# Exponentials of two head groups in one ScalarE instruction over two neighbouring PSUM banks

## The chip, the cores and the metric

The kernel runs on one core of one Trainium2 chip. The metric is the device time of one execution in microseconds (us); the time before is a median of three runs. The profile and the trace are of one further execution of the same kernel.

## The reference

Two transformer layers over 16 sequences of 512 tokens of width 128, in float32. Only what bears on the change is shown. In the first layer each sequence passes a global causal attention, then a local one (a band of 32 tokens), each with 16 heads of width 8 and 4 key/value heads, and beside them a mixture of 8 experts (two chosen for each token) and a shared one. The second layer has one attention head of width 128 and another mixture of experts.

```python
def sdpa(q, k, v, mask):
    scores = jnp.einsum('bhqd,bhkd->bhqk', q, k) / np.sqrt(HD).astype(np.float32)
    scores = jnp.where(mask, scores, jnp.float32(-1e+30))
    probs = jax.nn.softmax(scores, axis=-1)
    return jnp.einsum('bhqk,bhkd->bhqd', probs, v)
...
x = x + global_latent_attn(rmsnorm(x, norm1_w), ...)
x = x + local_gqa_attn(rmsnorm(x, norm2_w), ...)
...
top_w, top_i = jax.lax.top_k(logits, K)          # K = 2
gw = jax.nn.softmax(top_w, axis=-1)
for e in range(E):
    out = out + combine[:, e:e+1] * (gelu(xf @ w1[e] + b1[e]) @ w2[e] + b2[e])
```

## The kernel before

Each engine has an order written out by hand, and the engines meet by semaphores. Every engine runs a body for sequence 0, then a hardware loop over sequences 1 to 15, then a last body with only the second layer of the last sequence. The body for sequence s holds the first layer of s and, woven in, the second layer's attention and routing of s - 1. After the loop the second layer's experts are computed once.

One body of TensorE (PE): turn the normed input (`turn`, L1114), project it (L1291), twelve chunks of expert hidden layer (`hidden`, L1147), four products with the second expert weights (`second`, L1170), turn the heads (L1126), then **the global attention**: 40 units, each one head group (four heads that share a key/value head) of one query tile against one key tile, 128x512 scores. A unit's scores are a matrix product of 32 rows (L1198), for a diagonal tile after a mask (L1194); they are issued for two units at a time (`scores_g(i + 2)` when i is even), into two banks of a ring of four, `bank[2]` to `bank[5]`. ScalarE (ACT) takes the exponential of each unit (`exps`, L562) into a slot of `probs`; TensorE multiplies four units with the values (L1205) when the last of the four is there. After the last key tile of a query tile ACT copies the sums (`oparts_copy`, L568), TensorE turns them (L1214), VectorE (DVE) divides (L861, L862), and so on to the output projection (L1228). Then come four more chunks of hidden layer, a second norm, the local projections (L1345, L1347), eight chunks, and **the local attention**: 24 units of six query blocks, 128x384 scores, the last four 128x128.

Semaphores around the change: `filled` counts banks of the ring written, `evac` banks read. `scores` waits until all but two of the units ahead are read:

```python
use = filled.n
pe.wait_ge(evac.sem, evac.at(s, use + 2 - R))     # R = 4 banks
```

Between its exponentials ACT does other things, in order. In the global attention, after the exponential of unit 0, the exponential of the gate's difference (`gate_exp`, L594). It feeds a chain of DVE (`gate_weights`, L837 to L842) to the experts' weights `cw`, which TensorE turns in iteration 3 (L1322), in order between scores that it would otherwise be ready for. In the local attention, for the second layer of the sequence before: a copy of the turned stream (`l1_stream_copy`, L572) after unit 4, a copy of the values (L576) after unit 11, and a gate (`l1_gate`, L580) after unit 20. TensorE needs the stream copy for the router's logits (L1240). The gate's result is used by `l1_slots` on DVE, late in the body.

Of the kernel before, what the change touches and what calls it, by code (L numbers as in the profile page):

```python
# [5 lines left out]
F32 = mybir.dt.float32  # L6
# [4 lines left out]
ACT = mybir.ActivationFunctionType  # L11
AX = mybir.AxisListType

P = 128
# [3 lines left out]
H, KVH = 16, 4  # L18
HD = D // H
J = H // KVH  # L20
# [11 lines left out]
ATT_SCALE = 1.0 / float(np.sqrt(np.float32(HD)))  # L32
# [14 lines left out]
GLOBAL_UNITS = [(qt, g, kt) for qt in range(T) for kt in range(qt + 1) for g in range(KVH)]  # L47
# [63 lines left out]
ENDS = [2 * (q + 1) * (q + 2) - 1 for q in range(T)]  # L111
# [9 lines left out]
def program(nc, a, out, seqs=SEQS, dbg=None):  # L121

    ctx = ExitStack()
    with ctx, nc.allow_non_contiguous_dma("weights are laid out once"):
        def sb(name, shape, dt=F32):
            return ctx.enter_context(nc.sbuf_tensor(name, shape, dt))
# [19 lines left out]
        lift = sb("lift", [P, 1])  # L146
# [49 lines left out]
        probs = sb("probs", [P, 3 * KVH, LEN])  # L196
# [49 lines left out]

        small1 = sb("small1", [P, 2, T])

        bank = [ctx.enter_context(nc.psum_tensor(f"bank{i}", [P, 512], F32)) for i in range(8)]
        abank, ybank = bank[0], bank[1]  # L250
        ring = [bank[2], bank[3], bank[4], bank[5]]
        R = len(ring)
        TAIL_AT = RING_USES - 12

        def ring_at(use):

            return ring[use % R] if use < TAIL_AT else ring[(use - TAIL_AT) % 3]

        def yslot(k):

            return (ring[2] if k >= 6 * T and k % 2 else ybank)[:, k % T * P:(k % T + 1) * P]

        obank = bank[6]
        lbank = [bank[5], bank[6]]
# [63 lines left out]
        filled = Signal("filled", RING_USES)  # L328
        evac = Signal("evac", RING_USES)
        pv = Signal("pv", UNITS)  # L330
# [190 lines left out]
        def _(act):  # L521
# [3 lines left out]
            def body(s, l0, l1):  # L525
                r = s - 1

                def turned_copy(i, dst):
                    act.wait_ge(turned.sem, turned.at(s, i + 1))
                    turned_sb.inc(nc.scalar.activation(dst, misc[:, :], ACT.Copy))  # L530
# [16 lines left out]
                def squares(i, h):  # L547
                    act.wait_ge(qkv_read.sem, qkv_read.at(s, 2 * i + h + 1))
                    squared.inc(nc.scalar.activation(qn[:, 2 * h:2 * h + 2, :], qkv2(h, 0, QK), ACT.Square))
# [5 lines left out]

                def exps(i, first, n):

                    if i >= 3 * KVH:
                        act.wait_ge(pv.sem, pv.at(s, first + i - 3 * KVH + 1))
                    b = ring_at(evac.n)  # L560
                    act.wait_ge(filled.sem, filled.at(s, evac.n + 1))
                    evac.inc(nc.scalar.activation(probs[:, i % (3 * KVH), 0:n], b[:, 0:n], ACT.Exp, bias=lift[:, 0:1], scale=ATT_SCALE))  # L562

                def oparts_copy(blk, nq, last_unit):
                    if oparts_sb.n >= 2:
# [16 lines left out]
                if l0:  # L582
                    turned_copy(0, xnT[:, :])
                    xn_hi.inc(nc.scalar.activation(xnT_hi[:, :], misc[:, :], ACT.Copy))
                    gelus(1)
                    squares(0, 0)
                    gelus(1)
                    squares(0, 1)
                    gelus(3 * HC - 2)
                    heads_copies()  # L590
                    for i in range(len(GLOBAL_UNITS)):
                        if i == 1:
                            act.wait_ge(gate_in.sem, gate_in.at(s, 1))
                            gate_exp.inc(nc.scalar.activation(gd[:, 1, :], gd[:, 0, :], ACT.Exp))  # L594
                        exps(i, 0, J * P)
                        for q in range(T - 1):
                            if i == ENDS[q] + 2:
                                oparts_copy(q, P, ENDS[q])
                    oparts_copy(T - 1, P, ENDS[T - 1])
                    gelus(HC)  # L600
                    turned_copy(1, y2T[:, :])
                    gelus(1)
                    squares(1, 0)
                    gelus(1)
                    squares(1, 1)
                    gelus(2 * HC - 2)
                    heads_copies()
                    for i, (b, g) in enumerate(LOCAL_UNITS):
                        exps(i, len(GLOBAL_UNITS), J * LOCAL[b][1])
                        if b and g == 1:  # L610
                            oparts_copy(b - 1, LOCAL[b - 1][1], len(GLOBAL_UNITS) + 4 * b - 1)
                        if l1 and i == 4:
                            l1_stream_copy()
                        if l1 and i == 11:
                            l1_values_copy()
                        if l1 and i == 20:
                            l1_gate()
                    oparts_copy(len(LOCAL) - 1, LOCAL[-1][1], UNITS - 1)
                    gelus(3 * HC)
                else:  # L620
                    l1_stream_copy()
                    l1_values_copy()
                    l1_gate()
                if l1:
                    for qt in range(T):
                        n = (qt + 1) * P
                        act.wait_ge(l_max.sem, l_max.at(r, qt + 1))
                        if qt >= 2:
                            act.wait_ge(l_prT.sem, l_prT.at(r, qt - 1))
                        l_exp.inc(nc.scalar.activation(pr1[:, qt % 2, 0:n], lbank[qt % 2][:, 0:n], ACT.Exp, bias=top[:, 1, qt:qt + 1],  # L630
                                                       scale=L1_SCALE, accum_out=psums[:, 0, qt:qt + 1]))
# [886 lines left out]
```

## Time and profile before

| what | value |
|---|---|
| median of three runs | 2561.32 us (2560.13 to 2561.42) |
| the profiled execution | 2571.88 us |
| its span in the trace | 2570.1 us |
| mean granted TensorE clock in it | 0.949 |
| busy share of the span: PE, DVE, ACT, POOL | 85%, 46%, 52%, 10% |

The rows further down are of this execution. The span runs from the first to the last instruction of the trace; the execution's own time has 1.78 us around it. Where the trace merges instructions of one kind in a row, the first number is the start of the first and the second the time from there to the end of the last. ACT instructions follow one another with an overlap, so that a start can lie before the end of the one ahead.

### The profile page before, as it was taken

To read this page: it belongs to the slowest core of one execution; us is meant where nothing else is said; L and a number is where in the kernel's file an instruction comes from. 1 tells how busy PE (TensorE), PEld (TensorE's weight loads), DVE (VectorE), ACT (ScalarE), POOL (GpSimd) and SP (SyncE) were. 2 spreads that over 40 slices of the span, in tenths; PEclk is the share of its full clock that TensorE was granted. 3 is DMA by queue.
4 is the path that set the end of the run, shared out by engine and by line. 5 is a ranking of instruction groups with operands and counts; after the bars stand their busy time and mean duration, and the time that the engine had idled before them with its cause. 6 is when DMAs were issued, how large, how long until landed. Compare 5 with 4: busy or idle time off the path is not lost.

```text
span 2570.1 us, 44353 instructions
## 1 busy us (share of the span) xinstructions
PE 2194.1 (85%) x14182; PEld 1347.7 (52%) x14182; DVE 1186.0 (46%) x4584; ACT 1347.6 (52%) x2313; POOL 255.8 (10%) x262
## 2 busy tenths in 40 slices
PE   2899888898988989899888989989888898988954
PEld 1454545556455555645555464555546455554533
DVE  3344534635454463545446354553635445353542
ACT  2656555564656556465555546555464645545500
POOL 0000010101001010100101010010101001010035
PEclk9999999999999999999999999999999999999967
DMA  6000000000000000000000000000000000000002
GB/s 172 1 5 5 1 14 1 10 5 10 5 1 14 1 11 5 11 5 1 15 1 10 5 10 5 1 15 1 11 5 10 6 1 11 5 11 5 1 17 29
DMA packets 52764, 29.33 MB, mean 11 GB/s; under 512 B 16729, under 2 KB 49378, under 8 KB 52450
## 3 DMA queue, kind: packets, MB, share of 16 engines
q1 hardware_dynamic: 45538, 23.37, 3.4%
q0 software_dynamic: 6912, 2.18, 0.7%
q8 instruction: 148, 2.42, 0.4%
q14 instruction: 166, 1.36, 0.2%
HBM read 16.02 MB, written 10.63 MB: 10 GB/s over the span
## 4 chain that ended last, share of the span: by engine, by line
PE 53%; issue 25%; DVE 14%; ACT 4%; POOL 2%; DMA 2%; SPq 1%; POOLq 0%; ACTq 0%; DVEq 0%
PE bank L1170 14%; PE bank L1147 9%; PE bank L1205 5%; PE bank L1194 3%; PE bank L1198 3%; PE bank L1184 2%; PE bank L1214 2%; PE bank L1253 2%; PE bank L1291 2%; PE bank L1114 1%; PE bank L1228 1%; PE bank L1345 1%; PE bank L1347 1%; PE bank L1282 1%; POOL small L473 1%
## 5 line engine op out<-in xcount | busy, mean ns | idle before, releaser
L1170 PE MATMUL bank<-w,hidT 128*128 128x128 f32 x4608 | 653.3, 283 | 36.8 <-DVE acc L853 33.3
L1170 PEld LDWEIGHTS bank<-w,hidT 128*128 128x128 f32 x4608 | 572.1, 192 | 180.4 <-issue 90.3
L562 ACT ACTIVATE probs<-bank,lift 128x512 f32<-128x512 f32 (+2 forms) x1024 | 576.4, 639 | 114.9 <-PE bank L1198 109.3
L544 ACT ACTIVATE hidT<-bank,b 128x512 f32<-128x512 f32 x576 | 371.0, 696 | 257.0 <-PE bank L1147 256.6
L853 DVE SCALAR_TENSOR_TENSOR acc<-bank,cw,acc 128x128 f32<-128x128 f32 x512 | 172.6, 347 | 500.2 <-PE bank L1170 327.4
L473 POOL TENSOR_TENSOR small<-small,consts 128x4 f32<-128x4 f32 x66 | 67.1, 1017 | 2024.1 <-DVE small L722 957.9
L1205 PE MATMUL bank<-probs,V 128*32 128x512 f32 (+2 forms) x2048 | 245.5, 551 | 0.0
L1147 PE MATMUL bank<-xnT_hi,w_hi 128*128 128x512 f16 x576 | 236.7, 411 | 0.1
L1147 PE MATMUL bank<-xnT_hi,w_lo 128*128 128x512 f16 x576 | 234.3, 407 | 0.0
L1147 PE MATMUL bank<-xnT_lo,w_hi 128*128 128x512 f16 x576 | 232.2, 403 | 0.0
L568 ACT ACTIVATE oparts<-bank 128x384 f32<-128x384 f32 (+2 forms) x160 | 82.0, 512 | 278.4 <-PE bank L1205 278.4
L1198 PE MATMUL bank<-QKT 32*128 32x512 f16 (+2 forms) x1024 | 190.1, 358 | 9.5 <-ACT probs L562 9.5
L1194 PE MATMUL bank<-masks,ident 128*128 128x384 f16 (+2 forms) x640 | 164.6, 339 | 0.8
L554 ACT ACTIVATE QKT<-bank 128x640 f16<-128x640 f16 x128 | 80.9, 706 | 110.3 <-PE bank L1126 110.3
L867 DVE COPY oT<-bank 128x96 f32<-128x96 f32 (+2 forms) x160 | 42.3, 265 | 203.8 <-PE bank L1221 180.9
L495 POOL DMA_INDIRECT slot_d<-entry,slot x128 | 125.9, 984 | 45.2 <-issue 45.2
L861 DVE RECIPROCAL rden<-bank 96x16 f32<-96x16 f32 (+2 forms) x160 | 40.7, 254 | 190.1 <-PE bank L1214 190.1
L1198 PEld LDWEIGHTS bank<-QKT 32*128 32x128 f16 x1024 | 49.4, 91 | 144.8 <-issue 108.4
L1184 PE MATMUL bank<-masks,ident 128*128 128x512 f16 x320 | 85.8, 383 | 40.2 <-ACT QKT L554 40.2
L1214 PE MATMUL bank<-consts,oparts 128*96 128x128 f32 (+2 forms) x640 | 100.2, 279 | 20.3 <-ACT oparts L568 20.3
L530 ACT ACTIVATE xnT<-bank 128x512 f32<-128x512 f32 x16 | 9.6, 598 | 193.1 <-PE bank L1114 193.1
L1147 PEld LDWEIGHTS bank<-xnT_lo,w_hi 128*128 128x128 f16 x576 | 60.0, 104 | 79.3 <-issue 20.0
(199 smaller groups left out, 2687.9 us busy)
## 6 DMA issues: line engine op xcount, KB each, us to landing
x<-x_dram SPq DMA_DIRECT2D x17, 256.0 KB, 3.0
xn_d<-xn SPq DMA_DIRECT2D x16, 256.0 KB, 2.3
out_dram<-out_sb SPq DMA_DIRECT2D x16, 256.0 KB, 2.4
hidT<-in_L_ffn_w_dram SPq DMA_DIRECT2D x1, 2048.0 KB
slot_d<-entry,slot POOLq DMA_INDIRECT x128, 2.2
w_a<-in_L_ffn_W_dram SPq DMA_DIRECT2D x1, 1024.0 KB, 10.1
w_b<-in_L_ffn_V_dram SPq DMA_DIRECT2D x1, 1024.0 KB, 9.6
out_dram<-zero_rows_dram SPq DMA_DIRECT2D x1, 1024.0 KB, 12.1
```

The lines of the kernel that those rows point to most:

```text
L473: done.inc(nc.gpsimd.tensor_tensor(dst, src, const("half"), ALU.pow))
L495: l_scattered.inc(nc.gpsimd.indirect_dma_start(slot_d, bass.IndirectOffsetOnAxis(ap=slot[:, k, t:t + 1], axis=0), entry[:, k, t, :], None, ...
L544: evac.inc(nc.scalar.activation(hidT[:, k % 3, c, :], ring_at(evac.n)[:, :], ACT.Gelu, bias=b1[:, e, c:c + 1], scale=1.0 / W1_SCALE))
L562: evac.inc(nc.scalar.activation(probs[:, i % (3 * KVH), 0:n], b[:, 0:n], ACT.Exp, bias=lift[:, 0:1], scale=ATT_SCALE))
L853: yused.inc(nc.vector.scalar_tensor_tensor(acc[:, t, :], yslot(k), cw[:, t, e:e + 1], (acc if k >= T else x1)[:, t, :], ALU.mult, ALU.add))
L1147: ins = nc.tensor.matmul(ring_at(use)[:, :], w[:, e, c * P:(c + 1) * P], xh[:, :], start=(w is w1_hi and xh is xnT_hi), stop=(xh is xnT_lo))
L1170: ins = nc.tensor.matmul(y, hidT[:, n % 3, c, t * P:(t + 1) * P], w2[:, e, c, :], start=(c == 0), stop=(c == HC - 1 and e != E))
L1184: nc.tensor.matmul(b[:, :], ident16[:, :], masks16[:, 0, :].unsqueeze(1).to_broadcast([P, J, P]), start=True, stop=True)
L1194: nc.tensor.matmul(dst[d], ident16[:, :], masks16[:, m, at:at + nq].unsqueeze(1).to_broadcast([P, J, nq]), start=True, stop=False)
L1198: filled.inc(nc.tensor.matmul(dst[d], QKT[rows, J, k_off:k_off + P], QKT[rows, 0:J, q0:q0 + nq], start=not mask, stop=True))
L1205: pv.inc(nc.tensor.matmul(obank[VROWS * g:VROWS * (g + 1), 0:J * nq], V[:, vblk, g, :], probs[:, first_slot + g, 0:J * nq], start=first, s ...
L1214: ins = nc.tensor.transpose(misc[0:nq, j * P:(j + 1) * P], oparts[:, blk % 2, j * nq:(j + 1) * nq], ident)
```

## The change

The four ring banks become two tensors of two neighbouring banks each, `duo[0]` (banks 2 and 3) and `duo[1]` (banks 4 and 5). `exps` is now called for every second unit, waits until both banks are written and both slots of `probs` are free, and takes the exponential of both in one instruction of 2x512 (or 2x384, 2x128) columns; it raises `evac` by two. What ACT does between exponentials is placed anew, since a pair can't be split: the first gate follows the pair of units 0 and 1. In the local attention the stream copy follows units 4 and 5 and the copy of the sums of block 0, where it stood between unit 4 and unit 5; the second gate follows units 20 and 21 and the copy of the sums of block 4, where it stood between unit 20 and unit 21. TensorE, VectorE and GpSimd keep their instructions and their order.

```diff
+        bank = [psum("bank0", [P, 512]), psum("bank1", [P, 512])]
+        duo = [psum("bank2_3", [P, 2, 512]), psum("bank4_5", [P, 2, 512])]
+        bank += [duo[k][:, h, :] for k in range(2) for h in range(2)]
...
+        def duo_at(use):
+            return duo[use % R // 2]
...
                 def exps(i, first, n):
-                    if i >= 3 * KVH:
-                        act.wait_ge(pv.sem, pv.at(s, first + i - 3 * KVH + 1))
-                    b = ring_at(evac.n)
-                    act.wait_ge(filled.sem, filled.at(s, evac.n + 1))
-                    evac.inc(nc.scalar.activation(probs[:, i % (3 * KVH), 0:n], b[:, 0:n], ACT.Exp, bias=lift[:, 0:1], scale=ATT_SCALE))
+                    if i + 1 >= 3 * KVH:
+                        act.wait_ge(pv.sem, pv.at(s, first + i + 2 - 3 * KVH))
+                    act.wait_ge(filled.sem, filled.at(s, evac.n + 2))
+                    k = i % (3 * KVH)
+                    evac.inc(nc.scalar.activation(probs[:, k:k + 2, 0:n], duo_at(evac.n)[:, :, 0:n], ACT.Exp, bias=lift[:, 0:1], scale=ATT_SCALE), 2)
...
-                    for i in range(len(GLOBAL_UNITS)):
-                        if i == 1:
+                    for i in range(0, len(GLOBAL_UNITS), 2):
+                        exps(i, 0, J * P)
+                        if i == 0:
                             act.wait_ge(gate_in.sem, gate_in.at(s, 1))
                             gate_exp.inc(nc.scalar.activation(gd[:, 1, :], gd[:, 0, :], ACT.Exp))
-                        exps(i, 0, J * P)
...
                     for i, (b, g) in enumerate(LOCAL_UNITS):
+                        if i % 2:
+                            continue
                         exps(i, len(GLOBAL_UNITS), J * LOCAL[b][1])
-                        if b and g == 1:
+                        if b and g == 0:
                             oparts_copy(b - 1, LOCAL[b - 1][1], len(GLOBAL_UNITS) + 4 * b - 1)
```

First place: ACT in the loop's body, at the start of the global attention. Before:

```order
L562 ACT_TABLE_LOAD
L562 ACTIVATE probs<-bank,lift 128x512
L593 REGISTER_ALU
L594 ACTIVATE gd<-gd 128x4
L561 REGISTER_ALU
L562 ACTIVATE probs<-bank,lift 128x512
```

The same place of ACT now (`bank_3` and `bank_5` are the two tensors of two banks):

```order
L572 ACT_TABLE_LOAD
L572 ACTIVATE probs<-bank_3,lift 128x1024
L604 REGISTER_ALU
L605 ACTIVATE gd<-gd 128x4
L570 REGISTER_ALU
L572 ACTIVATE probs<-bank_5,lift 128x1024
```

The gate (`gd`) stood behind one exponential of 512 columns, and now stands behind one of 1024.

Second place: ACT in the loop's body, local attention, units 4 to 6. Before:

```order
L562 ACTIVATE probs<-bank,lift 128x384
L572 ACTIVATE xn1T<-bank 128x512
L561 REGISTER_ALU
L562 ACTIVATE probs<-bank,lift 128x384
L566 REGISTER_ALU
L567 REGISTER_ALU
L568 ACTIVATE oparts<-bank 128x384
```

And now:

```order
L572 ACTIVATE probs<-bank_3,lift 128x2x384
L576 REGISTER_ALU
L577 REGISTER_ALU
L578 ACTIVATE oparts<-bank 128x384
L582 ACTIVATE xn1T<-bank 128x512
```

The stream copy (`xn1T`) went from ahead of the copy of the sums (`oparts`) to behind it.

## Rows read from the trace of the kernel before

**Rows 1.** The page: the chain that ended last, share of the span by engine

```profile
PE 53%; issue 25%; DVE 14%; ACT 4%; POOL 2%; DMA 2%; SPq 1%; POOLq 0%; ACTq 0%; DVEq 0%
```

**Rows 2.** Groups by line and shape: count, busy us, mean ns, idle before

```profile
L562 ACT ACTIVATE probs<-bank,lift 128x512 f32<-128x512 f32 x640 | 392.4, 694 | 102.6 <-PE bank L1198 97.1
L562 ACT ACTIVATE probs<-bank,lift 128x384 f32<-128x384 f32 x320 | 164.4, 583 | 12.3 <-PE bank L1198 12.1
L562 ACT ACTIVATE probs<-bank,lift 128x128 f32<-128x128 f32 x64 | 21.5, 374 | 0.0
```

**Rows 3.** Timeline, one loop pass, start of the global attention: start, us, instruction

```profile
955.00 0.39 PE L1198 MATMUL bank<-QKT 32*128 32x512 f16 x2
...
955.42 0.69 ACT L562 ACTIVATE probs<-bank,lift 128x512 f32<-128x512 f32 x1 [0.58 <-PE bank L1198]
...
956.00 0.20 ACT L594 ACTIVATE gd<-gd 128x4 f32<-128x4 f32 x1
956.10 2.99 ACT L562 ACTIVATE probs<-bank,lift 128x512 f32<-128x512 f32 x5
...
956.83 0.39 PE L1198 MATMUL bank<-QKT 32*128 32x512 f16 x2 [0.59 <-ACT probs L562]
...
957.54 1.04 PE L1322 MATMUL bank<-consts,cw 128*9 128x128 f32 x8 [0.32 <-DVE cw L842]
```

**Rows 4.** What DVE and PE waited for at L837 and L1322, all passes

```profile
  ACT gd L594: 32.1, 16
...
  DVE cw L842: 5.1, 16
```

**Rows 5.** The chain that ended last, in time, same pass: start, us, what

```profile
960.53 0.30 ACT probs L562
...
961.10 0.70 ACT probs L562
...
961.85 0.61 PE bank L1194 x2
```

**Rows 6.** Timeline of PE, same pass

```profile
961.18 0.61 PE L1170 MATMUL bank<-w,hidT 128*128 128x128 f32 x4
...
968.80 0.61 PE L1170 MATMUL bank<-w,hidT 128*128 128x128 f32 x4
969.34 0.39 PE L1198 MATMUL bank<-QKT 32*128 32x512 f16 x2
```

**Rows 7.** Timeline, same pass, local attention, units 5 to 9

```profile
1025.06 0.49 ACT L568 ACTIVATE oparts<-bank 128x384 f32<-128x384 f32 x1 [1.48 <-PE bank L1205]
...
1027.07 0.96 PE L1240 MATMUL bank<-router,xn1T 128*128 128x8 f32 x8
...
1028.41 0.49 PE L1194 MATMUL bank<-masks,ident 128*128 128x384 f16 x2
```

**Rows 8.** Timeline, same pass, last two exponentials of the local attention

```profile
1045.61 0.62 ACT L562 ACTIVATE probs<-bank,lift 128x128 f32<-128x128 f32 x2
```

**Rows 9.** Timeline of POOL: one instruction at the start of passes 2, 9, 10, 15

```profile
333.45 1.16 POOL L482 TENSOR_TENSOR xnT_lo<-xnT,xnT_hi 128x512 f16<-128x512 f32 x1 [6.14 <-ACT xnT_hi L584]
...
1387.39 1.15 POOL L482 TENSOR_TENSOR xnT_lo<-xnT,xnT_hi 128x512 f16<-128x512 f32 x1 [4.25 <-ACT xnT_hi L584]
...
1540.65 1.15 POOL L482 TENSOR_TENSOR xnT_lo<-xnT,xnT_hi 128x512 f16<-128x512 f32 x1 [3.96 <-ACT xnT_hi L584]
...
2301.91 1.15 POOL L482 TENSOR_TENSOR xnT_lo<-xnT,xnT_hi 128x512 f16<-128x512 f32 x1 [4.06 <-ACT xnT_hi L584]
```

**Rows 10.** Timeline of PE, before the local projections: a short pass, then a long one

```profile
1301.57 0.92 PE L1114 MATMUL bank<-consts,y 128*128 128x128 f32 x4 [0.28 <-DVE y L981]
...
1303.25 1.35 PE L1345 MATMUL bank<-wl,y2T 128*128 128x160 f32 x8 [0.76 <-ACT y2T L530]
...
1451.64 0.92 PE L1114 MATMUL bank<-consts,y 128*128 128x128 f32 x4 [1.53 <-DVE y L981]
...
1453.32 2.49 PE L1345 MATMUL bank<-wl,y2T 128*128 128x160 f32 x8 [0.76 <-ACT y2T L530]
```

More of the change, by code:

```diff
@@ L247, in program, with psum @@
         small1 = sb("small1", [P, 2, T])
-        bank = [ctx.enter_context(nc.psum_tensor(f"bank{i}", [P, 512], F32)) for i in range(8)]
+        def psum(name, shape):
+            return ctx.enter_context(nc.psum_tensor(name, shape, F32))
+        bank = [psum("bank0", [P, 512]), psum("bank1", [P, 512])]
+        duo = [psum("bank2_3", [P, 2, 512]), psum("bank4_5", [P, 2, 512])]
+        bank += [duo[k][:, h, :] for k in range(2) for h in range(2)]
+        bank += [psum("bank6", [P, 512]), psum("bank7", [P, 512])]
         abank, ybank = bank[0], bank[1]
@@ L590, in body @@
                     heads_copies()
-                    for i in range(len(GLOBAL_UNITS)):
-                        if i == 1:
+                    for i in range(0, len(GLOBAL_UNITS), 2):
+                        exps(i, 0, J * P)
+                        if i == 0:
                             act.wait_ge(gate_in.sem, gate_in.at(s, 1))
                             gate_exp.inc(nc.scalar.activation(gd[:, 1, :], gd[:, 0, :], ACT.Exp))
-                        exps(i, 0, J * P)
                         for q in range(T - 1):
-                            if i == ENDS[q] + 2:
+                            if i + 1 == ENDS[q] + 2:
                                 oparts_copy(q, P, ENDS[q])
@@ L613, in body @@
                             l1_stream_copy()
-                        if l1 and i == 11:
+                        if l1 and i == 10:
                             l1_values_copy()
```

## The prediction

> **What bounds the kernel now.** I read the page first, for which engine sets the end: TensorE makes 53% of the chain that ended last, ScalarE (ACT) 4% [rows 1], though ACT is busy for half of the span (table above). So ACT's own time matters only where TensorE or something on its way waits for ACT, and 512 fewer instructions on ACT are no gain by themselves. Then the groups by shape, for what an exponential costs by its columns [rows 2]; then the timeline and the chain of one pass of the loop (the one from about 935 us), for the places where TensorE waits. There are few. At the start of the global attention it waits 0.59 us for the exponential of unit 1 and right after 0.32 us for `cw`, which hangs on the gate's exponential on ACT [rows 3]. At 961.85 us it takes up scores 0.05 us after the exponential of unit 7 ends [rows 5]. In the rest of the global attention and in the local one it waits for DVE or for copies of sums that themselves waited for TensorE, not for exponentials. All sixteen passes with a global attention have the waits for the gate and for `cw` [rows 4].
>
> **One instruction of 1024 columns.** An exponential of 512 columns takes 694 ns, of 384 columns 583 ns, of 128 columns 374 ns [rows 2]. That is (694 - 374)/384 = 0.833 ns a column. With 512 columns more: 694 + 427 = 1121 ns. Five in a row last 2.99 us [rows 3], so one follows another after (2.99 - 0.69)/4 = 0.575 us, an overlap of 0.12 us. A pair takes 0.575 + 0.694 = 1.27 us before and 1.12 us after: 0.15 us less from its start to the point at which both banks are free. The two score products of the first pair ran from 955.00 to 955.39 and the exponential of the first began at 955.42 [rows 3], when both were done, so waiting for both banks costs nothing. What the trace does not show is a read that goes on from one bank into the next. From below, the columns alone: 427 ns more than now; from above, as if they were two instructions without overlap: 2 x 694 = 1388 ns. I take 1121, since nothing in the three shapes speaks for a cost by the bank.
>
> The page "ScalarE: Activation LUTs" of the Trainium skill, in its section "What ACT_TABLE_LOAD costs", states about 280 ns + 0.833 ns a column for an instruction with a bias by pointer; by it the pair would take 1133 ns, 12 ns more than by the rows, and the gate below would be 0.01 us later for each pass. Rows and page agree on the slope.
>
> **The gate.** Before, it starts 0.58 us after the first exponential (956.00 against 955.42 [rows 3]). Now it stands behind the pair: 1.12 - 0.12 = 1.00 us after. That is 0.43 us later. Everything from it to TensorE is a chain without slack: DVE had been idle 32.1 / 16 = 2.0 us when the gate came [rows 4], and TensorE waited for `cw` at 957.54 [rows 3]. So L1322 goes to 957.96. Queued behind it are all later scores, products and expert work of TensorE, and they shift with it. What is gained just ahead doesn't help: scores of units 4 and 5 (956.83) can start at 955.42 + 1.12 + 0.04 = 956.58, 0.25 us earlier, but then TensorE waits 0.99 us for `cw` in place of 0.32.
>
> **Given back at 961.85.** There TensorE waited for unit 7 [rows 5]. Its own work would let it start 0.54 us after 961.18, as it does at 968.80 and 969.34 [rows 6], so at 961.72, 0.13 us earlier. With the pair the exponentials of units 6 and 7 end 1.12 us after 960.53, at 961.65, and no longer hold it. All of this is 0.43 later; the net shift is 0.43 - 0.12 = 0.31 us.
>
> **The rest of the exponentials** are hidden: TensorE is busy and ACT waits for it (102.6 us of idle time ahead of the 512-column form [rows 2]). They end 0.15 us earlier and nothing waits. The cover is TensorE's own queue of products between a pair of scores and the product with the values.
>
> **The stream copy** goes behind the copy of sums: it starts at about 1025.06 + 0.4 = 1025.5 and ends at 1026.1, while its user, L1240, comes at 1027.07. The pair of units 6 and 7, queued behind it, ends at 1026.0 + 0.9 = 1026.9; the scores that need it come at 1028.41 [rows 7]. Slack 1.0 and 1.5 us, so nothing. **The second gate** goes between the copy of the sums of block 4 and the last pair, which began at 1045.61: it puts that off by about 0.1 us, but the pair of 2x128 columns takes 374 + 107 = 481 ns in place of 0.62 us, so it ends at 1045.71 + 0.48 = 1046.19, against 1046.23 [rows 8]. The gate's own result is used much later. Nothing.
>
> **First sum.** Fifteen passes of the loop by 0.31, sequence 0 by 0.43 (no wait at the second place assumed there): 5.1 us. Against the profiled execution (span 2570.1, its own time 2571.88) that is 2577.0; against the median, which is 10.6 us shorter than the profiled execution, 2566.4.
>
> **What a later global attention sets off.** The start of a pass can be read on POOL [rows 9]. From 333.45 to 1387.39 there are seven passes, 150.56 us each; the next, to 1540.65, takes 153.26, with the same instructions; the last five of the thirteen that can be read so, to 2301.91, take 152.25 on average. One by one, four of the thirteen are 153.3 to 153.6, and the pass from 2301.91 on has the same slow stretch; the others are 150.2 to 151.2. The 3 us are TensorE's clock. In a long pass the local projections (L1345) last 2.49 us, in a short one 1.35 [rows 10], the lower and the higher of 1.2 and 2.4 GHz. In the long pass TensorE had run the hidden layer ahead of the norm at the full clock and then sat 1.53 us waiting for the norm; in the short one it had run slower there, under cover of the norm, waited only 0.28 us, and had the full clock after it [rows 10]. Which of the two comes depends on where the idle time at the end of the global attention falls, and the trace shows the drift: three early differences are 151.2, 150.2, 150.2, then four of 150.6, and only then do long ones come, five in the last seven passes. Passes that each end 0.4 us later lead to long ones. The change adds 0.31 us to each pass, in the same direction. If the five in seven held for all fifteen, there would be five or six more, 16 us. I take three more, at 3 us each: 9 us. The bounds are none and six or seven.
>
> **Sum.** 2561.3 + 5.1 + 9 = 2575.4, rounded 2575.
>
> **The rivals.**
> - *The gate's delay alone* (0.22): 2561.3 + 5.1 = 2566.4. For it: the three runs of before lie within 1.3 us and 10.6 us below the profiled execution, so outside the profile the passes may keep one length. Against: 10.6 us is itself about three or four long passes, and so their number does vary.
> - *Nothing to be seen* (0.16): the shift is taken up at a wait that doesn't move with TensorE, above all at the loop's end, where POOL or an instruction fetch may set the next pass; or the clock's slow stretch shrinks by what the pass got longer. 2561 to 2565. The chain shows TensorE all the way from the gate to the end of the pass, which speaks against.
> - *A gain* (0.07): fewer long passes, or `cw` not decisive. If `cw` came in time, TensorE would start L1322 by 0.25 + 0.32 = 0.57 us earlier than now, 9.1 us over 16 passes: 2552.2. The sign turns where the gate comes 0.12 us later than now, what 961.85 gives back; ACT's order puts it at 0.43. With three long passes fewer: 2561.3 + 5.1 - 9 = 2557.4.
> - *Reading over two banks is slower* (0.05): at 1388 ns the gate comes 0.27 us later still, 0.70 us, and the pair ends later than the two did, so nothing is given back: 0.70 x 16 = 11 us, 2572.5 without the clock.
> - *My forecast* (0.50): gate and clock, 2568 to 2588.
>
> **How the numbers follow.** The smallest difference that the measurement tells from none is about 0.2%, 5.1 us. Slower: 0.50 + half of the gate alone (0.11) + 0.05 = 0.66. The same: 0.11 + 0.16 = 0.27. Faster: 0.07. The range for 8 in 10 goes from 2560 (nothing seen, 2561 to 2565) to 2588 (5.1 and seven long passes): below lies the gain, above a run of long passes with a slower read. The likeliest case's own range is 2568 to 2588.
>
> **What the profile of the changed kernel would show.** (1) The exponential of 1024 columns at 1.12 us, that of 2x384 at about 0.90. (2) The gate 1.00 us after the start of the first pair, and PE's wait for `cw` at 0.99 us a pass, 16 us in all where it was 5.1. (3) No wait of L1198 for `probs` beyond 0.35 us a pass. (4) Units 6 and 7 no longer on the chain. (5) POOL's pass starts 150.5 to 150.9 apart where the pass is short, and more of them near 153.5. (6) No new wait at L1240 or L1205 in the local attention. The prediction is wrong if the instruction costs more than 1.2 us, if short passes don't get longer by about 0.3 us, or if the long ones become fewer.

## The result: slower by 1.85%

| | before | after |
|---|---|---|
| median | 2561.3 us (4 runs, 2560.13 to 2561.42) | 2609.03 us (4 runs, 2605.81 to 2609.85) |
| the profiled execution, its span | 2571.88, 2570.1 | 2609.85, 2608.0 |
| PE busy, and idle (span less busy) | 2194.1, 376.0 | 2189.9, 418.1 |

The ratio is 1.0185 (95% interval 1.0167 to 1.0203): 47.7 us more where I had forecast 14, and outside my range; the interval leaves open on which side of 2% the loss lies, but not that there is one. The two profiled executions differ by less, 38 us, since that of the kernel before was 10.6 us above its median. Between them PE's busy time fell by 4 us and its idle time rose by 42 us: the loss is TensorE standing idle.

The page of the changed kernel, the chain that ended last by engine [rows 1]:

```profile
PE 48%; issue 27%; DVE 16%; ACT 4%; POOL 2%; DMA 1%; SPq 1%; POOLq 0%; DVEq 0%; ACTq 0%
```

Groups by shape (count, busy us, mean ns, idle before), against [rows 2]:

```profile
L572 ACT ACTIVATE probs<-bank,lift 128x1024 f32<-128x1024 f32 x320 | 347.6, 1113 | 131.4 <-PE bank L1210 130.5
L572 ACT ACTIVATE probs<-bank,lift 128x768 f32<-128x768 f32 x160 | 140.3, 900 | 4.1 <-PE bank L1210 2.5
L572 ACT ACT_TABLE_LOAD x32 | 41.1, 1283 | 67.9 <-PE bank L1210 67.9
```

The instruction over two banks costs what I took for it (1113 ns for my 1121, 900 for my 900). The third row is the news: ACT idles 67.9 us, 2.1 us a time, **ahead of its 32 table loads, waiting for the scores**. The timeline at the start of the global attention, against [rows 3]:

```profile
976.36 0.39 PE L1210 MATMUL bank<-QKT 32*128 32x512 f16 x2
...
976.86 1.28 ACT L572 ACT_TABLE_LOAD   x1 [1.96 <-PE bank L1210]
...
978.16 1.11 ACT L572 ACTIVATE probs<-bank,lift 128x1024 f32<-128x1024 f32 x1
979.17 0.20 ACT L605 ACTIVATE gd<-gd 128x4 f32<-128x4 f32 x1
...
979.33 0.39 PE L1210 MATMUL bank<-QKT 32*128 32x512 f16 x2 [1.72 <-ACT probs L572]
...
980.71 1.04 PE L1334 MATMUL bank<-consts,cw 128*9 128x128 f32 x8 [0.99 <-DVE cw L854]
...
982.00 1.94 PE L1217 MATMUL bank<-probs,V 128*32 128x512 f32 x8
...
983.87 1.03 PE L1206 MATMUL bank<-masks,ident 128*128 128x512 f16 x2
```

The first exponential starts 1.80 us after the first scores, not 0.42. Between them stands the load of the exponential's table, which begins when the scores of both units are there. In the kernel before it followed the copies of the heads directly and was over at 954.84, while TensorE was still at the masks, ahead of the scores at 955.00 [rows 3]:

```profile
951.05 2.49 ACT L554 ACTIVATE QKT<-bank 128x640 f16<-128x640 f16 x4 [3.16 <-PE bank L1126]
...
953.56 1.28 ACT L562 ACT_TABLE_LOAD   x1
```

The load is written nowhere in the kernel; the compiler places it. The order of the built programs, with the semaphores that each instruction waits for, shows what changed: the wait for `filled` now comes ahead of the load. Before, then after:

```
L562 ACT_TABLE_LOAD
L562 ACTIVATE probs<-bank,lift 128x512 [waits filled]

L572 ACT_TABLE_LOAD [waits filled]
L572 ACTIVATE probs<-bank_3,lift 128x1024
```

The records of the two traces agree with this for all 32 loads of each. In the kernel before, the load has no wait and the exponential's own record holds one. In the changed kernel the wait is an instruction of its own, 0.03 us ahead of the load (it ends at 976.83 us in this pass), and the exponential's record holds none.

Everything after the load is late with it: the third pair's scores (979.33), the gate, `cw`. L1334 comes 4.35 us after the first scores, against 2.54: 0.43 by the gate's place, 1.38 by the later start of the first exponential (1.28 the load, 0.10 the wait for the second bank, as e1 below tells apart). Last in the timeline is a cost that the stall has in its wake: the first eight products with the values take 1.94 us, where they took 1.06 in the kernel before:

```profile
958.83 1.06 PE L1205 MATMUL bank<-probs,V 128*32 128x512 f32 x8
```

TensorE's granted clock is 0.50 of the full during these 1.94 us, the lower of 1.2 and 2.4 GHz, and 1.00 during the 1.06. The local attention has the same late load. Before, then after:

```profile
1017.56 1.28 ACT L562 ACT_TABLE_LOAD   x1
...
1018.90 0.34 PE L1198 MATMUL bank<-QKT 32*128 32x384 f16 x2
...
1019.27 2.00 ACT L562 ACTIVATE probs<-bank,lift 128x384 f32<-128x384 f32 x4 [0.42 <-PE bank L1198]
```

```profile
1043.47 0.34 PE L1210 MATMUL bank<-QKT 32*128 32x384 f16 x2
...
1043.91 1.28 ACT L572 ACT_TABLE_LOAD   x1 [1.80 <-PE bank L1210]
1045.21 1.69 ACT L572 ACTIVATE probs<-bank,lift 128x768 f32<-128x768 f32 x2
...
1046.16 0.50 PE L1206 MATMUL bank<-masks,ident 128*128 128x384 f16 x2 [0.69 <-ACT probs L572]
```

What PE waited for in the whole execution (us in total, times, longest), first before, then after, with [rows 4] for `cw` before:

```profile
PE bank L1126 <- DVE stack L804: 15.9, 22, 1.0
PE bank L1198 <- ACT probs L562: 9.5, 16, 0.6
```

```profile
PE bank L1210 <- ACT probs L572: 27.5, 16, 1.7
PE bank L1138 <- DVE stack L816: 23.2, 32, 1.0
PE bank L1334 <- DVE cw L854: 15.9, 16, 1.0
PE bank L1206 <- ACT probs L572: 9.8, 16, 0.7
```

The waits that the late load and the gate lengthen grow by 27.5 - 9.5 + 9.8 + (15.9 - 5.1) = 38.6 us. The wait for `stack` grows by 7.3, as a TensorE at the full clock ahead of it arrives earlier and waits longer, and a few others shrink, none by more than 1.7; the sum is the 42 us.

### The profile page after: what moved, and what is told of

Same layout as the page of the kernel before. It is cut to its first block, busy times and chain, and to the rows that moved or that the text cites. A ratio compares the mean times of both kernels' runs of the same rounds, so it can differ in the third digit from the quotient of the medians.

```text
span 2608.0 us, 43533 instructions
## 1 busy us (share of the span) xinstructions
PE 2189.9 (84%) x14182; PEld 1327.4 (51%) x14182; DVE 1186.8 (46%) x4584; ACT 1270.1 (49%) x1801; POOL 255.7 (10%) x262
## 4 chain that ended last, share of the span: by engine, by line
PE 48%; issue 27%; DVE 16%; ACT 4%; POOL 2%; DMA 1%; SPq 1%; POOLq 0%; DVEq 0%; ACTq 0%
PE bank L1182 13%; PE bank L1159 7%; PE bank L1217 5%; PE bank L1206 3%; PE bank L1210 3%; PE bank L1226 2%; PE bank L1265 2%; PE bank L1196 2%; PE bank L1303 2%; PE bank L1126 1%; PE bank L1240 1%; DVE stack L813 1%; POOL small L483 1%; PE bank L1294 1%; DVE qn L811 1%
## 5 line engine op out<-in xcount | busy, mean ns | idle before, releaser
L572 ACT ACTIVATE probs<-bank,lift 128x1024 f32<-128x1024 f32 (+2 forms) x512 | 501.2, 1006 | 135.5 <-PE bank L1210 133.1
L1217 PE MATMUL bank<-probs,V 128*32 128x512 f32 (+2 forms) x2048 | 255.3, 571 | 0.0
L1159 PE MATMUL bank<-xnT_hi,w_hi 128*128 128x512 f16 x576 | 231.2, 401 | 0.4
L1159 PE MATMUL bank<-xnT_hi,w_lo 128*128 128x512 f16 x576 | 228.6, 397 | 0.0
L1210 PE MATMUL bank<-QKT 32*128 32x512 f16 (+2 forms) x1024 | 193.8, 366 | 27.5 <-ACT probs L572 27.5
L1206 PE MATMUL bank<-masks,ident 128*128 128x384 f16 (+2 forms) x640 | 171.8, 352 | 9.8 <-ACT probs L572 9.8
```

The source lines that it names most:

```text
L572: evac.inc(nc.scalar.activation(probs[:, k:k + 2, 0:n], duo_at(evac.n)[:, :, 0:n], ACT.Exp, bias=lift[:, 0:1], scale=ATT_SCALE), 2)
L1159: ins = nc.tensor.matmul(ring_at(use)[:, :], w[:, e, c * P:(c + 1) * P], xh[:, :], start=(w is w1_hi and xh is xnT_hi), stop=(xh is xnT_lo))
L1206: nc.tensor.matmul(dst[d], ident16[:, :], masks16[:, m, at:at + nq].unsqueeze(1).to_broadcast([P, J, nq]), start=True, stop=False)
L1210: filled.inc(nc.tensor.matmul(dst[d], QKT[rows, J, k_off:k_off + P], QKT[rows, 0:J, q0:q0 + nq], start=not mask, stop=True))
L1217: pv.inc(nc.tensor.matmul(obank[VROWS * g:VROWS * (g + 1), 0:J * nq], V[:, vblk, g, :], probs[:, first_slot + g, 0:J * nq], start=first, s ...
```

## The experiments

Sixteen runs of fourteen kernels (e11 is the kernel of e1 again, e12 that of e6). "Pairs" means the changed kernel's exponentials, "single" those of the kernel before. In the table, "late by" is how much later than before L1322 (the turn of `cw`) starts after the first scores of the global attention (2.54 us before), and how much later L1240 (the router's product) after the first scores of the local one (8.17 us before): the mean over the passes from the third on, from PE's timeline. "Slow" counts in how many of the 16 passes the first products with the values after `cw` ran at the lower clock, in whole or in part (over 1.4 us for eight, where 1.06 is normal). Idle is the span less PE's busy time.

| kernel | late by, global / local | slow | PE busy, idle | ratio to before (95%) |
|---|---|---|---|---|
| before (profile) | 0 / 0 | 0 | 2194, 376 | 1 |
| the change | 1.81 / 0.92 | 13 | 2190, 418 | 1.0185 (1.0167-1.0203) |
| e1, e11: both loads early | 0.53 / 0.5 | 5, 1 | 2185, 403; 2180, 402 | 1.0025 (1.0012-1.0039), 1.0027 (1.0011-1.0044) |
| e2: global load early | 0.53 / 0.98 | 1 | 2176, 405 | 1.0039 (1.0026-1.0052) |
| e3: local load early | 1.91 / 0.30 | 15 | 2211, 414 | 1.0202 (1.0163-1.0241) |
| e8: raise by one | 0.56 / 0.4 | 1 | 2180, 399 | 1.0044 (1.0023-1.0065) |
| e5: single, loads late | 1.44 / 1.17 | 11 | 2189, 419 | 1.0162 (1.0120-1.0204) |
| e9: pairs in the local one alone | 0.01 / 0.90 | 0 | 2182, 387 | 0.9993 (0.9975-1.0011) |
| e16: single, local delay | 0.01 / 0.67 | 0 | 2183, 388 | 0.9997 (0.9973-1.0020) |
| e6, e12: single, gate late | 0.59 / 0.4 | 3, 5 | 2174, 404; 2182, 406 | 1.0077 (1.0049-1.0105), 1.0073 (1.0049-1.0096) |
| e13: single, global delay x1 | 0.58 / 0.5 | 1 | 2176, 408 | 1.0097 (1.0067-1.0127) |
| e14: x2 | 1.16 / 0.4 | 7 | 2186, 407 | 1.0113 (1.0084-1.0143) |
| e15: x3 | 1.74 / 0.1 | 16 | 2202, 404 | 1.0167 (1.0140-1.0193) |
| e4: pairs, gate first, loads early | -0.54 / 0.1 | 0 | 2181, 370 | 0.9926 (0.9908-0.9944) |
| e7: single, gate first | -0.48 / 0.0 | 0 | 2178, 371 | 0.9931 (0.9909-0.9954) |
| e10: e4, local load late | -0.54 / 0.89 | 0 | 2179, 378 | 0.9943 (0.9922-0.9965) |

(Local figures under 0.6 without a delay there are the clock: some passes run that stretch at the lower one. In the edits below small helper functions are written out in place. On the chips of e1 to e16 the kernel before took 2567 to 2573 us; ratios are within one chip.)

**Is it the table load?** e1 adds to the changed kernel a small exponential ahead of each attention, so the load comes with it and not behind the scores; e2 and e3 add it at one of the two.

```diff
                     heads_copies()
+                    nc.scalar.activation(spare[:, :], lift[:, 0:1], ACT.Exp)
                     for i in range(0, len(GLOBAL_UNITS), 2):
```

> The changed kernel with one addition: a small exponential of 128x1 on ScalarE right behind the copies of the turned heads, ahead of each of the two attentions, so that the table of exponentials is loaded there and not behind the wait for the first two score banks. The theory (the load of 1.28 us, which in the changed kernel stands behind the first scores, costs TensorE 1.38 us at the start of the global attention and 0.86 us at that of the local one in each of 16 passes, 36 us): these are gone, what is left is the gate's delay of 0.31 us a pass, so 2566, or up to 2575 if some passes are long by the clock. Rival (the instruction over two banks, or its pairing of waits, costs TensorE): 2600 to 2609, since nothing of that is changed. Rival (the gate's delay alone makes every pass a long one by the clock): about 2561 + 5 + 33 = 2599.

> As the run before, with the small exponential ahead of the global attention alone. If the two late loads cost separately, the local one is left: 16 x 0.86 = 14 us over the run before, about 2580. If the slow stretch of the clock that the changed kernel shows inside the global attention is set off there by the late load, it is gone too.

> As the first, with the small exponential ahead of the local attention alone. The late load of the global attention is left: 16 x 1.38 = 22 us over the first run, about 2588, and TensorE's wait for the experts' weights stays near 0.99 us a pass with L1334's counterpart 1.8 us later than in the kernel before. If the slow stretch within the global attention is set off there by the late load, it stays, and the time is up to 2600.

e1 took 2579.06 us against 2570.58 of before on the same chip, a ratio of 1.0025; e2 2579.48. e3 took 2623.75 us, 1.0202: no better than the change itself, and worse than the 2588 to 2600 that I expected of it, so the late load costs about twice what I gave it. So one instruction of 0.20 us ahead of the global attention takes away almost the whole loss, and the same one at the local attention nothing that stands out. The timeline of e1, same place:

```profile
963.58 1.28 ACT L568 ACT_TABLE_LOAD   x1
...
964.87 0.20 ACT L568 ACTIVATE spare<-lift 128x1 f32<-128x1 f32 x1
965.01 0.39 PE L1216 MATMUL bank<-QKT 32*128 32x512 f16 x2
...
965.53 1.11 ACT L576 ACTIVATE probs<-bank,lift 128x1024 f32<-128x1024 f32 x1 [0.46 <-PE bank L1216]
...
966.54 0.20 ACT L610 ACTIVATE gd<-gd 128x4 f32<-128x4 f32 x1
...
966.70 0.39 PE L1216 MATMUL bank<-QKT 32*128 32x512 f16 x2 [0.44 <-ACT probs L576]
968.08 1.04 PE L1340 MATMUL bank<-consts,cw 128*9 128x128 f32 x8 [1.00 <-DVE cw L860]
...
969.38 1.07 PE L1223 MATMUL bank<-probs,V 128*32 128x512 f32 x8
...
972.25 0.60 PE L1212 MATMUL bank<-masks,ident 128*128 128x512 f16 x2
```

This is the picture that my prediction drew, but for one thing: the exponential starts 0.52 us after the first scores, since it waits for the second bank too (before: 0.42). Hence `cw` is late by 0.53 and not by 0.43. The rival by which the pair itself, or its waits, costs TensorE falls.

**The same cause without the change.** e5 leaves the kernel before as it is and only puts a wait and a small exponential, with the load behind the wait, ahead of each attention. e8 leaves the change as it is but for how the first pair raises `evac`.

```diff
+                    act.wait_ge(filled.sem, filled.at(s, evac.n + 1))
+                    nc.scalar.activation(spare[:, :], lift[:, 0:1], ACT.Exp).then_inc(spare_sem, 2)
                     for i in range(len(GLOBAL_UNITS)):
```

```diff
-                    evac.inc(nc.scalar.activation(..., ACT.Exp, ...), 2)
+                    evac.inc(nc.scalar.activation(..., ACT.Exp, ...), 2 if i else 1)
+                    if i == 0:
+                        evac.inc(nc.scalar.activation(spare[:, :], lift[:, 0:1], ACT.Copy))
```

> The kernel before, with single exponentials of one bank and its own order, and one addition: ahead of each attention's first exponential ScalarE waits for the first bank of scores and then takes an exponential of 128x1, with the table load behind the wait. This is the suspected cause alone, without pairs and without the gate behind a pair. The theory: TensorE loses the 1.28 to 1.38 us and about 0.1 us for the small instruction at the global attention, and about 0.9 us at the local one, in each of 16 passes: 37 us, so 2598, give or take 10 for the clock. Rival (the pairs cost, the load is hidden): 2561 to 2563.

> The changed kernel, but the first pair's exponential of each attention raises the count of read banks by one, and a small copy of 128x1 behind it raises it by the other one. The order of the built program has the table load ahead of the wait again. If the load's place is the cause, this gives about what e1_table_early gives (2566 to 2575), up to 2 us more, since TensorE sees the second raise some 0.1 us later. If the load's place doesn't matter, 2605 to 2609.

e5: 2610.46 us, 1.0162, single exponentials and all (I had expected 2598, give or take 10). e5's program has the wait for `filled` ahead of the load, e8's has it on the exponential again, in all 32 places of each trace; e8 took 2580.74 us, 1.0044. So it is **the raise by two on the exponential that puts its wait ahead of the load**, and the load's place that costs. In e8 the load is early again:

```profile
965.27 1.28 ACT L573 ACT_TABLE_LOAD   x1
...
967.17 1.11 ACT L573 ACTIVATE probs<-bank,lift 128x1024 f32<-128x1024 f32 x1 [0.61 <-PE bank L1213]
```

In e5 the load (1.28 us) begins 0.47 us after the first scores:

```profile
976.95 0.39 PE L1206 MATMUL bank<-QKT 32*128 32x512 f16 x2
...
977.42 1.28 ACT L560 ACT_TABLE_LOAD   x1 [1.92 <-PE bank L1206]
...
978.82 0.67 ACT L568 ACTIVATE probs<-bank,lift 128x512 f32<-128x512 f32 x1
...
982.22 1.85 PE L1213 MATMUL bank<-probs,V 128*32 128x512 f32 x8
```

**The gate, alone.** e6 (and e12, the same kernel on the chip of e11) delays the gate by one single exponential; e7 puts it ahead of the first (`if i == 0`), e4 does that in the changed kernel with the local load early, e10 with the local load left late.

```diff
-                        if i == 1:
+                        if i == 2:
                             act.wait_ge(gate_in.sem, gate_in.at(s, 1))
                             gate_exp.inc(nc.scalar.activation(gd[:, 1, :], gd[:, 0, :], ACT.Exp))
```

> The kernel before, with the gate's exponential behind that of unit 1 in place of unit 0, so 0.58 us later, and nothing else. The gate's delay alone: 0.58 x 16 = 9 us, 2570.5. If a delay of this size drives passes into the long form by the clock, 2575 to 2600. If something at the pass's end absorbs it, 2561.

> The kernel before, with the gate's exponential ahead of that of unit 0, and nothing else. TensorE's wait of 0.32 us for the experts' weights goes: 5 us, 2556. What the pairs add to this is told by comparison with e4_gate_first (2552): 0.25 us a pass at the scores of units 4 and 5. If pairs bring nothing, both come out the same.

> The changed kernel with the gate's exponential moved ahead of the first pair of the global attention (it brings the table with it), and the small exponential ahead of the local attention. By the theory no table load stands behind scores, and the experts' weights are there when TensorE comes to them: 0.25 + 0.32 = 0.57 us a pass less than the kernel before, 2552, and lower if passes become short by the clock. The rival that the pair itself costs expects no less than 2595.

> The changed kernel with the gate's exponential moved ahead of the first pair and nothing else: the load of the global attention comes early with the gate, that of the local one stays late. Against e4_gate_first (0.9926 of before) the local late load is added. If it costs what TensorE waits for it, 14 us more: 0.998. If it is taken up by the clock: 0.992 to 0.995, and the late load of the global attention and the gate's place are the whole story of the change.

> The kernel of e1_table_early once more, to stand beside e12 on one chip. Pairs, loads early, TensorE reaches the experts' weights 0.53 us later after the first scores than before: 1.0025 measured. If pairs as such give TensorE nothing, this and e12 agree within 0.2%, since the weights come 0.53 and 0.59 us later; then one of the two first measurements was off. If pairs give back 0.12 us a pass and spare slow stretches, they differ by 0.5% again.

> The kernel of e6_single_gate_late once more, beside e11. Single exponentials, weights 0.59 us later: 1.0077 measured with a wide interval (1.0049 to 1.0105). The delay alone would be 0.59 x 16 = 9.4 us, 1.0037.

e6: 2588.26 us, 1.0077. e7: 2551.3 us, 0.9931. e4: 2552.26 us, 0.9926. e10: 2557.99 us, 0.9943. A gate 0.58 us later costs 19 us where 0.58 x 16 = 9 were to be expected; a `cw` 0.5 us earlier gains 18 us where 0.5 x 16 = 8 were. (That e4 took the 2552 us that I expected is luck: its gain is twice what I gave it, and the kernel before took 9 us more on this chip.) **e4 and e7 are faster than both kernels, and they agree within their intervals**: with the gate out of the way, pairs bring nothing that these runs can tell. The 0.25 us a pass that I expected of them there would be 4 us, 0.16%, less than either interval is wide. The rows of e7 show why the gate can go first: the load comes with it, under the masks, and `cw` is no longer waited for.

```profile
951.90 1.28 ACT L594 ACT_TABLE_LOAD   x1
...
953.19 0.20 ACT L594 ACTIVATE gd<-gd 128x4 f32<-128x4 f32 x1
953.34 0.39 PE L1198 MATMUL bank<-QKT 32*128 32x512 f16 x2
...
953.76 3.58 ACT L562 ACTIVATE probs<-bank,lift 128x512 f32<-128x512 f32 x6 [0.36 <-PE bank L1198]
...
955.08 0.39 PE L1198 MATMUL bank<-QKT 32*128 32x512 f16 x2 [0.50 <-ACT probs L562]
955.40 1.04 PE L1322 MATMUL bank<-consts,cw 128*9 128x128 f32 x8
```

e11 against e12, on one chip, gave 1.0027 and 1.0073 again. Both have `cw` late by 0.53 to 0.59 us, yet pairs are 0.46%, 12 us, better there, which they are not with the gate first (e4, e7). The 0.06 us of `cw` and the 0.12 us given back behind unit 7 explain 3 us of the 12. The rest stays open: the slow products are fewer in e11 (1 pass against 5), which is some 2 us more, and the two profiled executions differ by only 6 us.

**Why does one place cost double and the other nothing?** e9 has the change in the local attention alone. e13 to e15 put one, two, three extra exponentials of 128x512 (into free slots of `probs`) between the first scores and the first exponential of the kernel before; e16 puts two of 128x384 in the local attention. In these four the load stays early.

```diff
+                    act.wait_ge(filled.sem, filled.at(s, evac.n + 1))
+                    for k in range(times):
+                        nc.scalar.activation(probs[:, 8 + k, 0:n], ring_at(evac.n)[:, 0:n], ACT.Exp, bias=lift[:, 0:1], scale=ATT_SCALE)
                     for i in range(len(GLOBAL_UNITS)):
```

> The kernel before with pairs in the local attention alone, as in the changed kernel there (table load behind the first two score banks, other copies placed as in the change); the global attention has its single exponentials and the gate where it was. So the late load of the local attention alone, with no change at the gate. If it costs what TensorE waits for it, 16 x 0.86 = 14 us: 1.005 of the time before. If the slow stretches of the clock take it up, as the difference of 4 us between e2_early_global_only and e1_table_early suggests: 0.999 to 1.002.

> The kernel before with one extra exponential of 128x512 (into a free slot, its result unused) ahead of that of unit 0 in the global attention, once the first scores are there; table load early as before. TensorE 0.58 us later in each of 16 passes. Proportional: 9 us, 1.0036. A step of the clock that is reached already with 0.58 us: 1.007 or more, as e12 showed for a delay of 0.58 us at the gate alone. If the late load has a price of its own besides its duration, this series stays at its delays.

> Two such exponentials: 1.15 us later. Proportional: 18 us, 1.007. If a delay near that of the late load (1.38 us) sets off a slow stretch in the products with the values in each pass: 18 us and up to 16 x 1.5 = 24 us more, 1.015.

> Three: 1.73 us later. Proportional: 28 us, 1.011. With the slow stretch in each pass: 1.018 to 1.022; the profile then shows eight products with the values at about 1.94 us some 2 us behind the experts' weights, and not where the time is proportional.

> The kernel before with two extra exponentials of 128x384 ahead of the first of the local attention, 2 x 0.46 = 0.93 us later there, with the table load early; global attention as before. If a delay there is taken up, whatever makes it (as with the late load in e9): 0.998 to 1.002. If it was the change's other doings that gave it back in e9: 15 us, 1.006.

e9: 2570.21 us against 2573.22, no difference, with L1240 about 0.90 us later in each pass; e16: 2567.8 against 2568.92, none either, at 0.67. The plain delays would be 14 and 11 us, and the intervals are 5 to 6 us to either side. So a delay at the local attention of up to 0.9 us is given back, wholly or for the most part, whatever makes it. The global series: 2589.73 us (1.0097), 2597.53 (1.0113), 2611.5 (1.0167), for delays of 9, 19 and 28 us over 16 passes: 25, 29 and 43 us. Without any late load a delay of 1.74 us costs about what the change costs with 1.81. So the load has no price besides its delay that these runs show, and the price of a delay is neither proportional nor one step: in this series the first 0.58 us costs 2.7 times its length (1.9 to 3.5 by the interval), the next 1.16 us about its length. I had expected 1.0036 or 1.007 of the first and 1.018 to 1.022 of the last. (In pairs it is the other way round: the first 0.53 us, e1, costs 0.8 of its length, the next 1.38, e3, twice its length.)

The profile shows two things that TensorE's clock does. First, the stall sets off a slow stretch in its wake: eight products with the values at 1.06 us in all passes of the kernel before, slow in 1 pass at 0.58 us of delay, in 7 at 1.16, in all 16 at 1.74. PE's timeline in e15, behind a wait of 2.32 us:

```profile
979.37 0.39 PE L1204 MATMUL bank<-QKT 32*128 32x512 f16 x2 [2.32 <-ACT probs L567]
...
981.37 1.93 PE L1211 MATMUL bank<-probs,V 128*32 128x512 f32 x8
983.23 1.03 PE L1200 MATMUL bank<-masks,ident 128*128 128x512 f16 x2
```

Second, where other slow stretches fall. At the norm TensorE waits for DVE anyway, so work at the lower clock just ahead of it is free [rows 10]. The kernel before waited there 11.7 us, in 11 passes; e13 24.5 us, in 16, though its PE was busy 18 us less:

```profile
PE bank L1114 <- DVE y L981: 11.7, 11, 1.5
```

```profile
PE bank L1120 <- DVE y L987: 24.5, 16, 1.5
```

In e13 TensorE is at the full clock ahead of the norm (less busy, more wait): what it no longer loses to the clock there it waits out, and the delay stays. In e15, with a slow stretch right behind the stall in every pass, it waited there 2.4 us, in 4 passes:

```profile
PE bank L1120 <- DVE y L987: 2.4, 4, 1.5
```

By stage, mean us of a pass from the third on, from PE's timeline:

| from | to | before | change | e1 | e9 | e15 |
|---|---|---|---|---|---|---|
| first global scores | `cw` | 2.54 | 4.35 | 3.07 | 2.55 | 4.28 |
| `cw` | local projections | 44.68 | 45.83 | 44.94 | 44.74 | 46.12 |
| projections | first local scores | 17.96 | 17.07 | 17.50 | 17.76 | 16.70 |
| first local scores | router's product | 8.17 | 9.09 | 8.67 | 9.07 | 8.26 |
| ... last block's scores | next global scores | 63.24 | 62.29 | 63.60 | 62.34 | 63.32 |

The change loses 1.81 us at the first stage and 1.15 in the second, by the slow stretch behind the stall. It gets 0.89 back in the third, where its local projections are no longer slow, and what it loses at the local attention (0.92) it gets back at the last stage (0.95); e9 does the same there (0.90 lost, 0.90 back). A wait that doesn't move with TensorE could give back as much, but it is not what does it here. The longest wait of the last stage is that ahead of the next pass's first instruction, and it is as long as before; TensorE's own work there is shorter, above all the projections of the next pass, at a shorter mean for the same 128 products. Before, then the change (count, busy us, mean ns, and the wait under them; in e9 the mean is 499 ns and the wait 41.4 us):

```profile
L1291 PE MATMUL bank<-wg,xnT 128*128 128x200 f32 x128 | 47.1, 547 | 11.0 <-ACT xnT L530 11.0
PE bank L1114 <- issue: 41.3, 14, 5.1
```

```profile
L1303 PE MATMUL bank<-wg,xnT 128*128 128x200 f32 x128 | 39.9, 479 | 11.0 <-ACT xnT L540 11.0
PE bank L1126 <- issue: 41.4, 14, 5.4
```

That a delay moves the slow stretches is what these numbers show; a rule that would say ahead of time where they go, I have not found.

## Why the prediction was wrong

**The step that failed** is the sentence "The two score products of the first pair ran from 955.00 to 955.39 and the exponential of the first began at 955.42 [rows 3], when both were done, so waiting for both banks costs nothing". It took over the start of the first exponential from the kernel before. That start rested on a table load done early, between 953.56 and 954.84, and whether it stays early is decided by the built program: there the load had no wait before, and has one after. The rows of the order, as they stand under the change above, look alike there, since they don't name waits. The sum has no term for the load. That term is 1.28 us a pass at the global attention, 20 us as plain delay. As measured it is the difference between e1 and the change, 1.0185 - 1.0025 = 1.6%, 41 us, nearly all the loss. Some of the other 21 us goes with the slow stretch behind the stall: in the second stage of the table the change loses 1.15 us a pass and e1 0.26, which makes 14 us. The rest the stages don't show, as e1's profiled execution (2589.66 us) was itself 10.6 us above its median. Also, in "costs nothing" itself, the second bank costs 0.10 us.

Step by step:
- **The pair at 1.12 us, 2x384 at 0.90**: right (1.113, 0.900). The rival of a slower read over two banks is out.
- **The gate 1.00 us after the pair, wait for `cw` 0.99**: right in the profile (1.01, 0.99, and 15.9 us in all for my 16). Its price as a delay, with the loads early, came to 0.53 us a pass, not 0.43.
- **Given back at 961.85, 0.12 to 0.13 us**: there in e1, from `cw` to the next scores behind units 6 and 7: 968.08 to 972.25 is 4.17 us, against 957.54 to 961.85, 4.31 [rows 3, 5].
- **No wait of L1198 for `probs` beyond 0.35 us**: wrong, 27.5/16 = 1.72; with the load early 0.44.
- **No new wait in the local attention**: wrong, 9.8 us, from the late load. It costs no time in the end (e9), and the stream copy and second gate cost none either: e9 holds both.
- **Three more long passes, 9 us**: wrong in kind. The starts of the change's passes on POOL are 152.9 to 154.9 us apart, about as the long ones were, but for another reason: the local projections, slow in 5 of 16 passes before, are slow in none; the slow stretch lies in the global attention. I had forecast "more of them near 153.5" and would have read them as confirmation.
- **The sum without the load**: e1 measures 1.0025 and 1.0027, 6 to 7 us, where the first sum said 5.1 and the forecast 14. So the rival of the gate alone would have been the better forecast; but e12 shows the same delay at 1.0073 with single exponentials, so that agreement is partly luck.
- **The gain** if `cw` came in time: I wrote 9.1 us; e4 and e7 gave 18 to 19.

The page "ScalarE: Activation LUTs" of the Trainium skill says in "Step-by-step: what each stage is for" that the compiler has placed a table load right before the activation that needs it. The traces agree, and it should have sent me to that instruction. The same page of the Trainium skill, in "What ACT_TABLE_LOAD costs", gives 1283 ns for the load, which the rows repeat, and another 1380 ns of draining. Here nothing of that second part is seen, behind the load or ahead of it: the exponential starts at 978.16, 0.02 us after the load's end (976.86 + 1.28), and in the kernel before the load starts at 953.56, 0.02 us after the end of the copies (951.05 + 2.49). The Trainium skill's sum for a switch, 2.66 us, would by estimate have put the exponential of the change at 979.5.

## What to carry to other kernels

Look at where ScalarE's table loads stand and what each of them waits for, before and after an edit of the first activation of a new table; a load hidden under another engine's work is a cover that can be lost without a line of source about it. An early dummy activation (0.2 us) pins it. And a small instruction that starts a long chain to another engine, like the gate here, goes ahead of the wide ones: that was worth 0.7%, merging the wide ones nothing that could be measured.

## What the runs showed of the hardware

- An exponential over two neighbouring PSUM banks costs its columns alone: 1113 ns for 1024, against 694 for 512: 419 ns more, where the slope of the shapes before, 0.833 ns a column, gives 427.
- In the programs built here the exponential that raises a semaphore by two has its wait ahead of the table load (32 of 32 in the change, in e5 too); the one that raises it by one keeps it behind the load (32 of 32 in the kernel before and in e8).
- TensorE idle at the start of the global attention (its waits for `probs` and `cw` together) brought the slow products behind it in none of 16 passes at 0.5 to 0.9 us (before, e7), in 1 to 5 at 1.4 to 1.5 us (e1, e6, e13), in 7 at 1.9 to 2.1 (e14), in 11 to 16 at 2.1 to 2.8 (e5, the change, e3, e15).
- A delay of 0.58 us a pass at the start of the global attention cost 2.0 to 2.7 times its length (e6, e12, e13), one of 0.67 to 0.90 us at the local attention nothing that stands out (e16, e9).
- A table load took 1283 ns, and nothing else came with it: in the kernel before it started 0.02 us behind the copies ahead of it, in the change the exponential started 0.02 us behind its end.
